# First attention of a two-layer transformer: q and k projected once per sequence, limbs placed through DRAM

**Profiler page.** The page is one execution under the profiler, slowest core; times in us unless marked ns, Lnnn a source line. Parts: engine busy times, 40 slices in busy tenths (PEclk is TensorE's granted clock), DMA queues, the critical chain, the costliest instruction groups (busy, mean ns, idle before and its releaser), DMA issues. The chain is left out here.

```text
span 2069.1 us, 42023 instructions
## 1 busy us (share of the span) xinstructions
PE 1924.0 (93%) x12407; PEld 1406.1 (68%) x12409; DVE 1444.7 (70%) x3427; ACT 1086.5 (53%) x2016; POOL 546.8 (26%) x597
## 2 busy tenths in 40 slices
PE   5999999999999999963999968999999999999996
PEld 3566656666666666542888856888888888778885
DVE  6778888787777778748965544666666666666655
ACT  1655666555566556542333325555555556555562
POOL 1222222222222222212620004333333333333311
PEclk9999999999999999986999988999999999999998
DMA  2340000000000000201532220000000000000000
GB/s 69 98 113 22 20 20 16 19 20 20 20 17 18 20 20 20 87 1 63 184 126 79 73 89 11 11 11 10 10 10 10 10 10 10 10 10 10 10 6 10
DMA packets 86465, 72.22 MB, mean 35 GB/s; under 512 B 10128, under 2 KB 72720, under 8 KB 86160
## 3 DMA queue, kind: packets, MB, share of 16 engines
q1 hardware_dynamic: 82320, 63.20, 10.8%
q0 software_dynamic: 4096, 8.40, 1.3%
HBM read 33.81 MB, written 20.97 MB: 26 GB/s over the span
## 5 line engine op out<-in xcount | busy, mean ns | idle before, releaser
L467 ACT ACTIVATE probs<-ps_b 128x512 f32<-128x512 f32 (+1 forms) x704 | 382.4, 560 | 327.7 <-PE ps_b L283 321.3
L525 DVE TENSOR_REDUCE neg_max<-ps_a 128x1 f32<-128x512 f32 (+3 forms) x704 | 422.0, 635 | 73.4 <-PE ps_a L274 73.2
L283 PE MATMUL ps_b<-q_pk,k_z 128*128 128x512 f32 (+3 forms) x1024 | 339.6, 383 | 2.0 <-ACT probs L467 1.9
L659 POOL TENSOR_SCALAR_AFFINE_SELECT probs<-probs 128x512 f32<-128x512 f32 x256 | 162.4, 635 | 641.8 <-ACT probs L467 641.8
L271 PE MATMUL ps_a<-k_z,q_pk 128*128 128x512 f32 (+1 forms) x704 | 291.3, 415 | 9.5 <-DMA k_z<-k_pk 6.1
L271 PEld LDWEIGHTS ps_a<-k_z,q_pk 128*128 128x128 f32 x704 | 134.5, 191 | 86.4 <-DVE neg_max L525 62.2
L299 PE MATMUL ps_o<-probs,v_pk 128*32 128x512 f32 (+3 forms) x2048 | 191.0, 445 | 0.0
L283 PEld LDWEIGHTS ps_b<-q_pk,k_z 128*128 128x128 f32 x1024 | 179.9, 196 | 8.7 <-ACT probs L467 7.1
L274 PE MATMUL ps_a<-mask_b,ident_b 128*128 128x128 bf16 (+2 forms) x704 | 179.4, 255 | 0.0
L274 PEld LDWEIGHTS ps_a<-mask_b,ident_b 128*128 128x128 bf16 x704 | 67.7, 96 | 126.0 <-issue 107.9
L1427 PE MATMUL ps<-xn,phi_k 128*128 128x130 f32 x1024 | 118.5, 276 | 0.0
(11 more groups left out here) (284 smaller groups left out, 4178.5 us busy)
## 6 DMA issues: line engine op xcount, KB each, us to landing
k_z<-k_pk SPq DMA_DIRECT2D x256, 64.0 KB, 2.0
x_sorted<-zeros SPq DMA_DIRECT2D x12, 512.0 KB, 4.8
x_in<-x_sorted SPq DMA_DIRECT2D x24, 256.0 KB, 2.8
y_sorted<-y_go SPq DMA_DIRECT2D x24, 256.0 KB, 2.3
w_gu<-in_w_gate SPq DMA_DIRECT2D x16, 256.0 KB, 2.8
w_gu<-in_w_up SPq DMA_DIRECT2D x16, 256.0 KB, 3.1
w_dn<-in_w_down SPq DMA_DIRECT2D x16, 256.0 KB
out<-x_res SPq DMA_DIRECT2D x16, 256.0 KB, 2.3
```

Source lines behind the costliest of these rows:

```text
L283: last = pe.matmul(ps_b[score_bank(B_BANKS, g, u)][:, h * n:(h + 1) * n], k_z[:, g, h0 + h, kb * P:(kb + 1) * P], q_pk[:, g, 0:n], start=( ...
L467: act.activation(probs[:, s % 2, h0:h0 + heads, 0:n], ps_b[score_bank(B_BANKS, g, u)][:, 0:heads * n].rearrange("p (h c) -> p h c", h=head ...
L525: dve.tensor_reduce(neg_max[:, ga % 2, s, h0:h0 + heads], ps_a[score_bank(A_BANKS, ga, u)][:, 0:heads * n].rearrange("p (h c) -> p h c", h ...
L659: pool.affine_select(out=diag, in_=diag, compare_op=ALU.is_ge, fill=0.0, base=0, pattern=[[0, GH], [-1, P]], channel_multiplier=1).then_in ...
```

**Starting point.**

- median of 3 runs: 2074.74 us (2072.51 to 2076.98)
- the profiled execution's own time: 2071.28 us
- span of the profiled execution: 2069.1 us
- TensorE busy: 1924.0 us, 93% of the span
- VectorE busy: 1444.7 us, 70%
- ScalarE busy: 1086.5 us, 53%
- GpSimd busy: 546.8 us, 26%
- transfers k_z<-k_pk: 256 of 64 KB, median 2.0 us

**Reference program.**

```python
qkv = x @ w_qkv + b_qkv                      # x: layer norm of (16, 512, 128)
q, k, v = jnp.split(qkv, 3, axis=-1)
q, k, v = (to_heads(q), to_heads(k), to_heads(v))        # nh = 16, hd = 8
scores = jnp.einsum('bhid,bhjd->bhij', q, k) * attn_scale
scores = jnp.where(j >= i, scores, -jnp.inf)
attn = jax.nn.softmax(scores, axis=-1)
out = jnp.einsum('bhij,bhjd->bhid', attn, v)
return out.transpose(0, 2, 1, 3).reshape(B, S, H) @ w_out + b_out
```

**Change tried.** q and k are projected once per sequence for all 16 heads, in the last group of the body two sequences ahead (the pipeline gets one more body, -2). ScalarE writes the high part and VectorE the low part of both (kq_hi, kq_lo). Six stores per sequence copy them to scratch tensors in DRAM, in the order (group, head, limb row), and eight loads per group bring 24 rows of each head into k_z and q_pk. The loads share a queue with the stores, and the first ones with the loads of x. The rows of ones in k_z are written once. The maximum is added out of place, into q_max. v is projected in the sequence before its own, VectorE adds its bias into v_new, and GpSimd copies that to v_pk. The weights are a quarter as wide. Some semaphores take the place of others. The diff, cut to its core:

```diff
             def bulk(b, g):
-                if b == 0:
+                if b == -1:
+                    if g == 0:
+                        sp.wait_ge(s_x12, 16)
                     for n in range(3 + g, NB, GROUPS):
-                        sp.dma_start(x_res[:, n * NT:(n + 1) * NT, :], x_dram[n]).then_inc(s_xr, 16)
+                        sp.dma_start(x_res[:, n * NT:(n + 1) * NT, :], x_dram[n]).then_inc(s_x12, 16)
                 if b == 1:
                     if g == 0:
                         sp.wait_ge(s_set, 5)
@@ -237,19 +246,38 @@
                     if exists(bp):
-                        wait_first(sp, mem["own_sp"], s_fin, bp, 2 * STEP4, 2 * gp + 1, 2 * STEPS)
+                        if gp == 0:
+                            wait_first(sp, mem["own_sp"], s_kq_out, bp, STORES, STORES, STORES * NB)
                         wait(sp, s_b, b, UNIT, UNITS * g, UNITS * STEPS)
-                        for h in range(GH):
-                            rows = slice(SLOT * h, SLOT * (h + 1))
-                            sp.dma_start(k_z[rows, gp, h, :].bitcast(F32),
-                                         k_pk[rows, gp % 2, :].bitcast(F32)).then_inc(s_kz[gp % 2], 16)
-            sp.wait_ge(s_kz_zero, 1)
+                        for i in range(2):
+                            scratch = kq_dram[i][ds(bp, 1), gp].squeeze(0)
+                            for h in range(GH):
+                                rows = slice(SLOT * h, SLOT * h + SLOT_ROWS)
+                                dst = k_z[rows, gp, h, :] if i == 0 else q_pk[rows, gp, :]
+                                sp.dma_start(dst.bitcast(F32), scratch[h]).then_inc(s_kz[gp], 16)
+                    n = b + 2
+                    if g == GROUPS - 1 and exists(n):
+                        for i in range(2):
+                            wait_first(sp, mem["own_sp"], s_fin, n, 2, i + 1, 2 * NB)
+                            scratch = kq_dram[i][ds(n, 1)].squeeze(0).rearrange("g h r n -> (g h) r n")
+                            for c in range(LIMBS):
+                                source = kq_lo if c == LOW_LIMB[i] else kq_hi
+                                sp.dma_start(scratch[:, HD0 * c:HD0 * (c + 1), :],
+                                             source[:, i, :].bitcast(F32)).then_inc(s_kq_out, 16)
+            sp.wait_ge(s_kz_zero, 2)
+            sp.wait_ge(s_set, 6)
+            sp.wait_ge(s_stage, 16 * len(SPLIT_WEIGHTS))
+            for h in range(GH):
+                sp.dma_start(k_z[SLOT * h + MAXROW_HI:SLOT * h + MAXROW_LO + 1, :, h, :].bitcast(F32),
+                             ones_row[:].unsqueeze(1).broadcast_to([2, GROUPS, SEQ])).then_inc(s_stage, 16)
+            body(-2)
             body(-1)
             body(0)
             body(1)
-            with sp.Fori(2, NB - 1) as b:
+            with sp.Fori(2, NB - 2) as b:
                 body(b)
+            body(NB - 2)
             body(NB - 1)
...
                         if u == 0:
-                            wait(pe, s_fin, ba, 2 * STEP4, 2 * ga + 2, 2 * STEPS)
-                            wait(pe, s_kz[ga % 2], ba, SPREAD, 16 * GH * (ga // 2 + 1), SPREAD * NB)
+                            wait(pe, s_kz[ga], ba, LOADS, LOADS, LOADS * NB)
...
                             last = pe.matmul(ps_b[score_bank(B_BANKS, g, u)][:, h * n:(h + 1) * n],
-                                             k_z[:, g, h0 + h, kb * P:(kb + 1) * P], q_pk[:, g, 0:n],
+                                             k_z[:, g, h0 + h, kb * P:(kb + 1) * P], q_max[:, g % 2, 0:n],
...
-            def project(b, g, i):
-                bp, gp = shifted(b, g, 3)
-                if not exists(bp):
-                    return
-                if i == 0:
...
-                w = (w_k, w_q)[i][:, :, gp, :]
-                three_passes(ps_m[i][:], ((w[:, 0], w[:, 1]), (xt_hi[:], xt_lo[:]))).then_inc(s_proj, 1)
...
             def side_jobs(b, g, s):
-                bp, gp = shifted(b, g, 3)
-                if s == 0:
-                    project(b, g, 0)
-                    project(b, g, 1)
+                if (g, s) == (3, 0) and exists(b + 2):
+                    wait(pe, s_xl, b, 1, 3, NB)
+                    for i in range(2):
+                        (m0_free, m1_free)[i](b, g, s)
+                        three_passes(ps_m[i][:], ((w_kq[i][:, 0], w_kq[i][:, 1]), (xt_hi[:], xt_lo[:]))
+                                     ).then_inc(s_proj, 1)
...
                 if g == 0:
                     if exists(b - 1):
+                        m0_free(b, g, s)
                         wait(pe, s_attn, b, STEP4, 0, STEPS)
                         for t in range(NT):
                             last = pe.transpose(ps_m[0][:, t * P:(t + 1) * P], attn[:, t, :], ident[:])
                         last.then_inc(s_atps, 1)
                     if exists(b + 1):
-                        wait(pe, s_xn, b, 1, 2, NB)
+                        m1_free(b, g, s)
+                        wait(pe, s_xl, b, 1, 2, NB)
                         for t in range(NT):
-                            last = pe.transpose(ps_m[1][:, t * P:(t + 1) * P], xn[:, t, :], ident[:])
-                        last.then_inc(s_mx, 1)
+                            x_pair = (xt_hi[:, t * P:(t + 1) * P], xt_lo[:, t * P:(t + 1) * P])
+                            last = three_passes(ps_m[1][:, t * P:(t + 1) * P], (x_pair, (w_v[:, 0], w_v[:, 1])))
+                        last.then_inc(s_vps, 1)
                 if g == 1 and exists(b - 1):
+                    m1_free(b, g, s)
                     wait(pe, s_at, b, 1, 0, NB)
                     for t in range(NT):
                         last = pe.matmul(ps_m[1][:, t * P:(t + 1) * P], attn_t[:, t * P:(t + 1) * P], w_o[:],
                                          start=True, stop=True)
                     last.then_inc(s_ops, 1)
                 if g == 2 and exists(b - 1):
+                    m0_free(b, g, s)
                     wait(pe, s_xn2, b, 1, 0, NB)
                     for t in range(NT):
                         last = pe.transpose(ps_m[0][:, t * P:(t + 1) * P], xn2[:, t, :], ident[:])
                     last.then_inc(s_n2ps, 1)
+                if g == 2 and exists(b + 2):
+                    m1_free(b, g, s)
+                    wait(pe, s_xn, b, 1, 3, NB)
+                    for t in range(NT):
+                        last = pe.transpose(ps_m[1][:, t * P:(t + 1) * P], xn[:, t, :], ident[:])
+                    last.then_inc(s_mx, 1)
...
             def high_half(b, g, i):
-                bp, gp = shifted(b, g, 3)
-                if exists(bp):
-                    wait(act, s_proj, bp, 2 * STEP4, 2 * gp + i + 1, 2 * STEPS)
-                    wait(act, s_fin, bp, 2 * STEP4, 2 * (gp - 1) + i + 1, 2 * STEPS)
-                    act.activation(half[:, i, :], ps_m[i][:], ACT.Identity, bias=b_qk_lo[:, 1 - i, gp:gp + 1],
-                                   scale=lo_rows[:, 1 - i:2 - i]).then_inc(s_half, 1)
+                n = b + 2
+                if g == 3 and exists(n):
+                    wait(act, s_proj, n, 2, i + 1, 2 * NB)
+                    wait(act, s_kq_out, n, STORES, 0, STORES * NB)
+                    act.activation(kq_hi[:, i, :], ps_m[i][:], ACT.Identity, bias=b_kq[:, i:i + 1]).then_inc(s_half, 1)
...
             def finish_projection(b, g, i):
-                bp, gp = shifted(b, g, 3)
-                if not exists(bp):
-                    return
-                if i == 0:
-                    wait(dve, s_kz[gp % 2], bp, SPREAD, 16 * GH * (gp // 2), SPREAD * NB)
-                wait(dve, s_half, bp, 2 * STEP4, 2 * gp + i + 1, 2 * STEPS)
-                dve.scalar_tensor_tensor((k_pk[:, gp % 2, :], q_pk[:, gp, :])[i], ps_m[i][:],
-                                         b_qk[:, 1 - i, gp:gp + 1], half[:, i, :].bitcast(F32), ALU.add,
-                                         ALU.subtract).then_inc(s_fin, 1)
+                n = b + 2
+                if g == 3 and exists(n):
+                    wait(dve, s_half, n, 2, i + 1, 2 * NB)
+                    wait(dve, s_kq_out, n, STORES, 0, STORES * NB)
+                    dve.scalar_tensor_tensor(kq_lo[:, i, :], ps_m[i][:], b_kq[:, i:i + 1],
+                                             kq_hi[:, i, :].bitcast(F32), ALU.add, ALU.subtract).then_inc(s_fin, 1)
...
+                        if (g, s) == (1, 0) and exists(b + 1):
+                            wait(dve, s_vps, b, 1, 2, NB)
+                            wait(dve, s_v, b, 1, 1, NB)
+                            dve.tensor_tensor(v_new[:], ps_m[1][:].rearrange("p (t d) -> p t d", t=NT),
+                                              b_v[:].unsqueeze(1).broadcast_to([P, NT, D]), ALU.add).then_inc(s_vn, 1)
...
                         if s == 2 and exists(bm):
                             wait(dve, s_mps, bm, STEP4, gm + 1, STEPS)
-                            dve.tensor_tensor(q_pk[:, gm, :], ps_m[0][:], q_pk[:, gm, :].bitcast(F32),
```

(189 more changed lines are left out.)

28 lines of the change are left out of this document (3 added, 25 removed).

**Outcome.** Run time went down by 1.2%.

The changed kernel takes 2050.38 us (median of 4 runs, 2046.96 to 2052.59), the kernel before 2074.68 us over its 4 runs: a ratio of 0.9879, 95% interval 0.9867 to 0.9890. That is 24 us faster, where 46 us were forecast; the profiled span fell from 2069.1 to 2045.2 us.

The account below looks back on a forecast made before the run. The prediction took TensorE to bound the kernel. Its terms, -67 for matmuls, -7 for combinations, +15 for gaps and +13 for the start, sum to -46 us: 2074.74 to 2029 us, range 2002 to 2058.

Parts of the forecast that it names:

- TensorE sets the pace: From 500 to 600 us TensorE was taken as the limit: busy 99.13 of 100 us, VectorE 79.63, ScalarE 58.75.
- 48 sets of 1.40 us leave TensorE, 67 us: Projecting once per sequence leaves 16 sets of six projection matmuls in place of 64, taking 67 us off TensorE.
- 7 us more from VectorE's combinations: Combinations leaving VectorE were to win half of a weight load's 0.84 us idle, at one group in three: 7 us.
- 15 us come back as gaps: Projections partly fill gaps where scores wait for maxima and exponentials; 15 us of the 67 us were to return.
- The start costs 13 us net: At the kernel's start, first-sequence stores and x transfers lengthen the wait, narrower weights shorten it: 13 us net lost.
- The 24 us of transfers: At the start, 1.57 MB of stores and 1.84 MB of x precede the first loads: 24 us at 142 GB/s, less overlap.
- the 8 us from narrower weights: At the start, splitting weights of 128 columns instead of 512 saves about three quarters of 2.8 us four times: 8 us.
- The way to a slower kernel: Loads sharing a queue with stores come late, stalling TensorE 11 us in each of 15 sequences: about 2190 us; slower 0.06.

**Why the kernel became faster, and by half of what was forecast.**

The direction was right and the time lay in the range. What missed is the size: 46 us were forecast and 24 measured, and the step that failed is the term for what comes back of the 67 us. Main cause: most of the removed matmuls had filled time in which TensorE, without them, waits for VectorE's maxima and ScalarE's exponentials. With as many matmuls put back into the changed kernel, 67 us of them cost only 17.5 us, so 50 us had come back and not 15. It was so without the change too: leaving out four of the six matmuls of 48 sets in the kernel before, 45 us of work, gained 9.4 us.

- **TensorE sets the pace.** This was read from its busy share, 99.13 of 100 us, and it was only half true. Where the projections stood, VectorE's chain (four maxima, the layer norm statistics, the next maximum) is as long as TensorE's work beside it. The Trainium skill, "Perfetto Trace Analysis", section "Identifying the Most-Contended Engine", says that the busy share of matmuls is no good measure of how near a kernel is to its limit, as matmuls are pipelined. The runs here agree with it: 67 us of matmuls put back cost 17.5 us.
- **48 sets of 1.40 us leave TensorE, 67 us.** The size of the work was right: from the first matmul of the set in group 2 to the tile behind it, it is again 1.40 us (560.42 to 561.82).
- **7 us more from VectorE's combinations,** the instructions that wrote the low parts of q and k. Nothing came of it where it was read. The 0.84 us that a weight load idles there stand in the changed kernel too (556.18), and from the fourth tile to the next it is 1.67 us in both. It was never idle time of the matmuls, as TensorE multiplies probabilities by v meanwhile:

```profile
509.95 1.07 PE L299 MATMUL ps_o<-probs,v_pk 128*32 128x512 f32 x8
```

  What was won beside the 67 us lay elsewhere and was not forecast: in group 0 TensorE had waited for the bias add of v, 0.66 us per sequence or 11 us in 16.
- **15 us come back as gaps: the failed step.** In the three groups of each sequence that lost their projection, the way from the first to the fourth score tile of the second block of queries grew from 1.59 to 2.99, from 1.50 to 2.79 and from 1.50 to 2.00 us. That is 3.19 us of the 4.20 removed in every sequence, or 51 us in 16. With it the sum is 67 + 11 - 51 = 27 us, where the stretch from the first to the last maximum add became 30.2 us shorter; 3 us are open. Two readers hold the tiles. The fourth tile needs the bank of the first (three banks serve these tiles), and its maximum stands behind the statistics on VectorE: moving those one block later in the changed kernel took TensorE's wait for maxima from 17.9 to 1.5 us (of 600) and the kernel from 2050.38 to 2021.95 us. So 28 us of the 51 are shown to be the statistics. The other 23 us are still there after that move, as 2.00 us in place of 1.50 to 1.59 us in all three groups. There the trace has the third tile for the exponentials start some 0.3 us later than before the change, as it waits for ScalarE; no run isolated this. The trace of before held a sign of the first: the weights of the fourth tile already waited 0.18 us for that maximum.
- **The start costs 13 us net.** The first maximum starts 13.1 us later (38.70 in place of 25.58), the first maximum add only 8.2 us. The 13 was right by luck, as the errors of its parts cancelled. The 24 us of transfers were too many, since DMA moves 247 GB/s from 20 to 40 us where 142 had been used; by that rate the 3.41 MB of stores and x take 14 us, an estimate. And the 8 us from narrower weights did not come. They were counted from a cast of 512 columns that took 2.82 us, but the next cast of that width in the same trace took 0.42 us. VectorE before the change:

```profile
8.65 0.42 DVE L629 CAST w_k<-probs 128x512 fp32r<-128x512 f32 x1
...
25.58 2.69 DVE L525 TENSOR_REDUCE neg_max<-ps_a 128x1 f32<-128x512 f32 x4 [3.82 <-PE ps_a L274]
```

  VectorE in the changed kernel:

```profile
4.99 2.82 DVE L640 CAST w_k<-probs 128x128 fp32r<-128x128 f32 x1
...
8.06 1.58 DVE L640 CAST w_q<-probs 128x128 fp32r<-128x128 f32 x1
...
9.88 0.22 DVE L640 CAST w_v<-probs 128x128 fp32r<-128x128 f32 x1
...
10.74 0.86 DVE L554 BATCH_NORM_STATS2 stat<-x_res 128x6 f32<-128x128 f32 x4
...
38.70 6.49 DVE L538 TENSOR_REDUCE neg_max<-ps_a 128x1 f32<-128x512 f32 x11 [12.56 <-PE ps_a L301]
```

GpSimd's timeline there:

```profile
0.81 6.92 POOL L690 MEMSET k_z<- 128x8192 f32 x1 [0.29 <-POOLq L1939]
7.67 1.88 POOL L691 MEMSET q_pk<- 128x2048 f32 x1
```

  The casts end at 7.81 and 9.64 us, right behind the fills of GpSimd (7.73 and 9.55 us), and a cast of the same size beside no fill takes 0.22 us. The long cast was long because of the fill, not of its width, and the change has a second fill (q_pk). So the statistics of the first sequence begin at 10.74 us, before the change at 10.66.
- **The way to a slower kernel,** k and q coming late from DRAM in every sequence, did not come: TensorE waits for no transfer between 200 and 800 us.

**What to carry to other kernels.**

Before work is counted as saved on an engine that is busy 99% of the time, find what releases the next instruction behind it: if that is another engine's chain which runs without a gap beside the work, the time comes back as a wait. Read it from the starts of the same instructions in both kernels, since matmuls' modelled ends hide gaps. When work goes, look again at the small jobs that stood beside it: moving the layer norm statistics one block later gained 28 us after the change and lost 22 us before it, where the move made two new waits. An idle weight load is not an idle TensorE: see first whether matmuls run meanwhile.

**What the runs showed of the hardware.**

- A VectorE cast of 128 columns took 2.82 and 1.58 us while GpSimd filled a buffer, and 0.22 us without. The Trainium skill, "SBUF — State Buffer", section "Who interferes with whom", says that VectorE's copies, casts and tensor_scalar can take a pair of ports that GpSimd uses too, and that the later of the two waits until the other's instruction ends. The trace of the changed kernel agrees: the casts end 0.08 and 0.09 us behind the fills. No run took the fills away.
- The four normalisations in block 1 of group 2 took 1.42 us in the changed kernel, where one of GpSimd's selects (0.65 us) starts 0.18 us behind them, and 1.11 us before the change, where the select was over. That the overlap makes the difference was not isolated by a run.
- Between 20 and 40 us the core moved 247 GB/s with stores, loads and x together, while 142 was the most in any window of 20 or 100 us of the kernel before up to 1000 us.
